# Routing and dispatch of two mixture-of-experts layers as one stage in four sets of tokens

### What does this kernel compute?

```python
xf = layernorm(x).reshape(-1, 256)               # 4096 tokens
scores = sigmoid(xf @ gate_w.T)                  # layer 1; softmax of logits in layer 2
_, topk_idx = top_k(scores + gate_bias, 2)       # 8 experts, 2 per token
w = take_along_axis(scores, topk_idx)            # layer 1: divided by their sum
for e in range(8):                               # hidden 176 in layer 1, 512 in layer 2
    out += (silu(xf @ g_e.T) * (xf @ u_e.T)) @ down_w[e].T * w_e
shared = (silu(g) * y) @ shared_dw.T             # layer 1 only, hidden 352
```

### What was edited?

Routing and dispatch become one stage without a barrier between them, and work in four sets of 8 tiles. Each expert has a region of 4096 + 128 rows in `routed_rows`, so that a token's row depends on the counts of earlier tokens alone. The counts are summed by matmuls that add into one PSUM bank (8 for the first set, 9 for each later one, in place of two for all tiles). When all sets are counted, a table `ROW_OF` of the row at which each tile begins is made, and `expert_stage` loads each tile from the row that it reads there. The zero fill is gone: the padding of the last tile of each region is written by eight DMAs from a constant. ScalarE writes the normalised tokens, with scale and bias; the logits stay in PSUM. The loops are written out, in these orders (`n` is a set, `g` a group; `hs` is zero in layer 2):

```diff
+REGION = TOKENS + P
+SETS = 4
+ST = TILES // SETS
+SGR = GROUPS // SETS
 # GpSimd
-            for n in range(TOPK):
-                wait(g, scattered, 16 * TILES * n)
-                nc.gpsimd.tensor_copy(slots, SLOT[:, n, :]).then_inc(slots_in, 1)
...
-                for t in range(TILES):
-                    g.indirect_dma_start(
...
+            def scatter(n, c):
+                g_.wait_ge(slots_in, 1 + n if c else 1)
+                g_.wait_ge(placed, n * TOPK + c + 1)
+                for t in range(n * ST, (n + 1) * ST):
+                    g_.indirect_dma_start(
...
+            g_.wait_ge(xn_ready, ST)
+            scatter(0, 0)
+            inverse_std(3)
+            scatter(1, 0)
+            second_slots(0)
+            scatter(0, 1)
+            scatter(2, 0)
+            second_slots(1)
+            scatter(1, 1)
+            scatter(3, 0)
+            second_slots(2)
+            scatter(2, 1)
+            second_slots(3)
+            scatter(3, 1)
 # VectorE
+            moments(0)
+            moments(1)
+            shift(0)
+            shift(1)
+            turned(0)
+            turned(1)
+            moments(2)
+            v.wait_ge(c_load, 144)
+            pick(0)
+            turned(2)
+            turned(3)
+            place(0)
+            shift(2)
+            moments(3)
+            weigh(0)
+            pick(1)
+            if hs:
+                gated(0)
+            turned(4)
+            turned(5)
+            place(1)
+            shift(3)
+            weigh(1)
+            pick(2)
+            if hs:
+                gated(1)
+            turned(6)
+            turned(7)
+            place(2)
+            weigh(2)
+            pick(3)
+            if hs:
+                gated(2)
+            place(3)
+            map_tiles()
+            weigh(3)
+            if hs:
+                for g in range(SETS - 1, GROUPS):
+                    gated(g)
 # TensorE
+            def count(n):
+                pe.wait_ge(picked, n + 1)
...
+                T_.matmul(out, TRI[:, :], picks, start=True, stop=False)
+                for d in range(1, ST):
+                    at = d * EXPERTS
+                    ins = T_.matmul(out[:, at:], ONES[:, :], picks[:, 0:ST * EXPERTS - at],
+                                    start=False, stop=(n == 0 and d == ST - 1))
+                if n:
+                    ins = T_.matmul(out.rearrange("p (t e) -> p t e", e=EXPERTS), ONES[:, :],
+                                    EQS[n][:, :].unsqueeze(1).to_broadcast(te), start=False,
+                                    stop=True)
+                ins.then_inc(counted, 1)
...
+            pe.wait_ge(c_load, 144)
+            turn(0)
+            route(0)
+            for n in range(1, SETS):
+                turn(n)
+                route(n)
+                count(n - 1)
+                if hs:
+                    share(n - 1)
+            count(SETS - 1)
             if hs:
+                for g in range(SETS - 1, GROUPS):
+                    share(g)
 # expert_stage, SyncE
+            def rows(t):
+                at = slice(t, t + 1) if isinstance(t, int) else bass.ds(t, 1)
+                row = sp.value_load(ROW_OF[0:1, at], min_val=0, max_val=XS_ROWS - P)
+                return xs[bass.ds(row, P), :]
             for n in range(AHEAD):
-                sp.dma_start(XG[n][:, :], xs_rounds[0, n]).then_inc(x_load[n], 16)
+                sp.dma_start(XG[n][:, :], rows(n)).then_inc(x_load[n], 16)
 # first stage, SyncE
-            for xs in routed:
-                rows = xs.rearrange("(i p r) d -> i p r d", p=P, r=2)
-                with sp.Fori(0, blocks) as i:
-                    sp.dma_start(rows[i, :, :, 0:D], EMPTY[:, :, :]).then_inc(z_fill, 16)
```

More of the change, by code:

```diff
@@ L104, in mamba_stage @@
 def mamba_stage(nc, X, x_dram, w_in, ln_w, ln_b, dt_bias, a_log, d_skip, norm_w, w_out,
-                w_fc1, b_fc1, w_fc2, b_fc2, ident_d, tri_d, mask_d, rows_d, pairs_d, side_d, keep_d,
-                fill_d, routed):
+                w_fc1, b_fc1, w_fc2, b_fc2, ident_d, tri_d, mask_d, rows_d, pairs_d, side_d,
+                keep_d):
     with ExitStack() as ctx:
@@ L849, in _ @@
                 T.transpose(put("PAD", 0)[:, 0:P], IDENT[:, :], IDENT[:, :]).then_inc(pp_full, 1)
[L851 to L995, removed]
@@ L998, in dispatch_stage, with route_stage @@
-def dispatch_stage(nc, XN, HTA, LOG, WT, EXP_OF, SHARED, gate_bias, w_sgate, w_sdown, tri_d,
-                   rev_d, tile_d, step_d, slot_d, xs, hs):
+REGION = TOKENS + P
+SPARE = EXPERTS * REGION
+SPARES = 2 * AHEAD
+XS_ROWS = SPARE + SPARES * P
+YS_ROWS = SLOTS + (EXPERTS + SPARES) * P
+SETS = 4
+ST = TILES // SETS
+SGR = GROUPS // SETS
+def route_stage(nc, X, XN, HTA, WT, EXP_OF, ROW_OF, SHARED, w_router, gate_bias, w_sgate,
+                w_sdown, consts, weight_loads, w_load, xs, hs):
@@ new lines, in route_stage @@
+        EPSC = sb("EPSC", [P, ST])
+        PAUSE = sb("PAUSE", [P, 1])
+        STAT = sb("STAT", [P, ST, 6])
+        MV = [sb(f"MV{n}", [P, ST, 2]) for n in range(SETS)]
+        VE = sb("VE", [P, ST])
+        RSTD = [sb(f"RSTD{n}", [P, ST]) for n in range(SETS)]
+        NMR = [sb(f"NMR{n}", [P, ST]) for n in range(SETS)]
+        te = [P, ST, EXPERTS]
+        SC = [sb(f"SC{n}", te) for n in range(SETS)]
+        EQ = [sb(f"EQ{n}", te) for n in range(SETS)]
+        O = [[sb(f"O{n}_{c}", te) for c in range(TOPK)] for n in range(SETS)]
@@ L1022, in dispatch_stage @@
+        EQS = [sb(f"EQS{n}", [P, EXPERTS]) for n in range(SETS + 1)]
+        SEL, HIT, T, POSF = (sb(n, te) for n in ("SEL", "HIT", "T", "POSF"))
+        M = sb("M", [P, ST])
+        R = sb("R", [P, ST])
+        PF = sb("PF", [P, ST])
+        WSUM = sb("WSUM", [P, ST])
+        CNT = sb("CNT", [P, EXPERTS])
+        TOT = sb("TOT", [P, EXPERTS])
         CMP = sb("CMP", [P, EXPERTS, TILES])
@@ L1024, in dispatch_stage @@
         CE = [sb(f"CE{n}", [P, EXPERTS]) for n in range(2)]
-        BASE = sb("BASE", [P, EXPERTS])
-        CMT = sb("CMT", [P, ETILES, EXPERTS - 1])
-        EXF = sb("EXF", [P, ETILES])
+        GAP = sb("GAP", [P, EXPERTS])
+        CMT = sb("CMT", [P, XS_TILES, EXPERTS])
+        CMG = sb("CMG", [P, XS_TILES, EXPERTS])
+        EXF = sb("EXF", [P, XS_TILES])
+        ROWF = sb("ROWF", [P, XS_TILES])
+        PADF = sb("PADF", [P, EXPERTS])
+        PAD = sb("PAD", [P, EXPERTS], I32)
         POS = sb("POS", [P, TOPK, TILES], U32)
-        SLOT = sb("SLOT", [P, TOPK, TILES], I32)
-        PC = pb("PC", [P, 2, TILES * EXPERTS])
+        PP = [pb(f"PP{n}", [P, GROUP]) for n in range(2)]
+        PR = pb("PR", [P, ST, EXPERTS])
+        PC = pb("PC", [P, ST * EXPERTS])
         HSC = [min(P, hs - P * m) for m in range(-(-hs // P))]
@@ L1039, in dispatch_stage @@
             PGT = [pb(f"PGT{n}", [P, GROUP]) for n in range(2)]
-            PP = [pb(f"PP{n}", [P, GROUP]) for n in range(2)]
         c_load = sem("c_load")
-        vec = sem("vec")
+        s_load = sem("s_load")
+        prep = sem("prep")
+        chain = sem("chain")
+        stats = sem("stats")
+        gps = sem("gps")
+        rstd = sem("rstd")
+        nmr_ready = sem("nmr_ready")
+        xn_ready = sem("xn_ready")
+        pp_full = sem("pp_full")
+        pp_read = [sem(f"pp_read{n}") for n in range(2)]
+        l_full = sem("l_full")
         scores_in = sem("scores_in")
@@ L1046, in dispatch_stage @@
         counted = sem("counted")
+        totalled = sem("totalled")
+        ranked = sem("ranked")
         placed = sem("placed")
-        scattered = sem("scattered")
         slots_in = sem("slots_in")
-        s_load = sem("s_load")
+        scattered = [sem(f"scattered{n}") for n in range(SETS)]
+        mapped = sem("mapped")
+        padded = sem("padded")
         hid_full = sem("hid_full")
@@ L1053, in dispatch_stage @@
         hs_ready = sem("hs_ready")
-        out_full = sem("out_full")
-        out_read = [sem(f"out_read{n}") for n in range(2)]
-        block = ctx.enter_context(nc.Block())
-        flat = LOG[:, :, :, :].rearrange("p g c e -> p (g c) e")
         V = nc.vector
+        plan = []
+        for n in range(SETS):
+            plan += [("T", g, k) for g in range(n * SGR, n * SGR + SGR) for k in range(KD)]
+            if hs and n:
+                plan += [("Y", n - 1, c) for c in range(GT)]
+        if hs:
+            plan += [("Y", g, c) for g in range(SETS - 1, GROUPS) for c in range(GT)]
+        seat = {name: u for u, name in enumerate(plan)}
         def over_e(t):
@@ L1064, in over_t, with tiles @@
             return t.unsqueeze(1).to_broadcast(te)
+        def tiles(n):
+            return slice(n * ST, (n + 1) * ST)
+        block = ctx.enter_context(nc.Block())
         @block.sync
         def _(sp):
-            for dst, src in ((TRI, tri_d), (REV, rev_d), (TIDX, tile_d), (STEP, step_d),
-                             (GB, gate_bias)):
-                sp.dma_start(dst[:, :], src).then_inc(c_load, 16)
```

(286 more changed lines are left out.)

197 lines of the change are left out of this document (27 added, 170 removed).

### What does the profiler show before the change?

One profiled execution on the slowest core, in us unless ns is written; L12 is line 12 of the kernel. 1 busy time (PEld: TensorE's weight loads), 2 busy tenths in 40 slices (PEclk: granted clock), 3 DMA queues, 4 the chain that ended last, 5 costly groups with the idle time before them and its releaser, 6 DMA issues. The chain is left out here.

```text
span 2924.3 us, 43074 instructions
## 1 busy us (share of the span) xinstructions
PE 2428.3 (83%) x13752; PEld 1443.3 (49%) x13753; DVE 1503.2 (51%) x3211; ACT 1151.5 (39%) x2371; POOL 772.8 (26%) x994
## 2 busy tenths in 40 slices
PE   7999999999769899605999999999996309999980
PEld 4666557665655577504543333433334305666650
DVE  4544444444551133284879899899923402222227
ACT  3333333333212112123468888788883101111112
POOL 2333223333326033323420020110203261212112
PEclk9999999999869999857999999999996559999995
DMA  8940000000212022325613223133003121111115
GB/s 220 169 22 0 0 0 0 0 0 0 60 35 97 25 90 87 99 89 120 158 59 45 36 32 46 23 45 44 3 2 131 70 90 50 45 47 44 46 43 172
DMA packets 136102, 171.63 MB, mean 59 GB/s; under 512 B 37944, under 2 KB 107928, under 8 KB 135960
## 3 DMA queue, kind: packets, MB, share of 16 engines
q1 hardware_dynamic: 122936, 134.48, 20.9%
q0 software_dynamic: 13056, 35.73, 3.4%
HBM read 92.24 MB, written 78.00 MB: 58 GB/s over the span
## 5 line engine op out<-in xcount | busy, mean ns | idle before, releaser
L1952 DVE TENSOR_REDUCE at_M<-at_MRING 128x1 f32<-128x512 f32 x1024 | 637.3, 684 | 101.1 <-PE at_MRING L2162 97.9
L2069 ACT ACTIVATE at_PB<-at_RING 128x512 f32<-128x512 f32 x1024 | 554.8, 597 | 100.5 <-PE at_RING L2174 71.6
L2190 PE MATMUL at_PO<-at_PB,at_VS 128*17 128x256 f32 x4096 | 321.7, 386 | 10.6 <-ACT at_OS L2076 10.6
L2174 PE MATMUL at_RING<-at_QS,at_KS 49*128 49x512 f32 x1024 | 276.1, 500 | 6.6 <-DMA at_QS<-shift_rows 6.6
L1319 ACT ACTIVATE ex_SG<-ex_PGA 128x176 f32<-128x176 f32 (+1 forms) x146 | 66.7, 457 | 527.8 <-PE ex_PGA L1369 527.8
L1342 DVE TENSOR_TENSOR ex_HH<-ex_SG,ex_PUP 128x176 f32<-128x176 f32 (+1 forms) x146 | 74.7, 512 | 366.0 <-PE ex_PUP L1369 366.0
L2162 PE MATMUL at_MRING<-at_KS,at_QS 48*128 48x512 f32 x1024 | 228.2, 414 | 22.3 <-DMA at_KS<-qk_rows 19.9
L1369 PE MATMUL ex_PGA<-moe_WU,ex_XT 128*128 x584 | 203.6, 472 | 18.1 <-issue 10.4
L2174 PEld LDWEIGHTS at_RING<-at_QS,at_KS 49*128 49x128 f32 x1024 | 110.2, 184 | 206.0 <-ACT at_PB L2069 164.0
L1409 PE MATMUL ex_PY<-moe_WD,ex_HT 128*128 (+1 forms) x864 | 211.2, 381 | 0.0
L1369 PE MATMUL ex_PUP<-moe_WU,ex_XT 128*128 x584 | 194.3, 456 | 0.0
(11 more groups left out here) (258 smaller groups left out, 4069.4 us busy)
## 6 DMA issues: line engine op xcount, KB each, us to landing
ex_XG<-routed_rows SPq DMA_DIRECT2D x160, 128.5 KB, 2.1
routed_rows<-mb_EMPTY SPq DMA_DIRECT2D x80, 256.0 KB, 9.0
cb_GY<-expert_rows SPq DMA_DIRECT2D x32, 512.0 KB, 5.0
at_QS<-qk_rows SPq DMA_DIRECT2D x96, 128.0 KB, 4.7
at_KS<-qk_rows SPq DMA_DIRECT2D x96, 128.0 KB, 7.5
qk_rows<-at_HI SPq DMA_DIRECT2D x16, 512.0 KB
qk_rows<-at_LO SPq DMA_DIRECT2D x16, 512.0 KB
moe_WU<-in_up SPq DMA_DIRECT2D x8, 1024.0 KB
```

What stands on the lines that cost most here:

```text
L1952: V.tensor_reduce(M2[q % 2][:, e, pair, qt, half:half + 1], MRING[u % NM][:, :], AX.X, ALU.max).then_inc(m_read, 1)
L2069: A.activation(PB[(2 * p + e) % PBUF][:, :], take("S", p, e)[:, :], ACT.Exp, scale=SCALE).then_inc(ring_read, 1)
L2174: T.matmul(put("S", p, e)[:, :], KS[rows, 2 * quad + pair, kt * P:(kt + 1) * P], QS[rows, 2 * quad + pair, g * GROUP:(g + 1) * GROUP], sta ...
L2190: ins = T.matmul(PO[32 * j:32 * j + VW, cols], VS[b][:, kt, head * VW:(head + 1) * VW], PB[(4 * step + j) % PBUF][:, cols], start=(kt == 0 ...
```

### What were the times without the change?

| what | before |
|---|---|
| time, median of 3 (lowest to highest) | 2926.35 us (2920.98 to 2926.53) |
| profiled execution: time, span | 2926.03 us, 2924.3 us |
| busy PE, DVE, ACT, POOL | 83%, 51%, 39%, 26% |
| layer 1: first DMA issue of routing | 781.70 us |
| layer 1: first DMA issue of dispatch, of the experts | 836 to 842 us (constants arrive), 999.88 us |
| layer 2: first DMA issue of routing, of dispatch, of the experts | 2239.20, 2294.56, 2411.96 us |
| granted TensorE clock 790 to 831 us, 880 to 1000 us, 2242 to 2412 us | 0.50, 1.00, 0.50 |

### What happened to the run time?

The edit saved 0.9% of the run time.

The kernel after takes 2901.22 us (median of 6 runs, 2891.1 to 2909.15) against 2926.44 us before (6 runs beside it); the ratio is 0.991, 95% interval 0.9891 to 0.9929. That is some 25 us faster; 13 were forecast.

The account below looks back on a forecast made before the run. Layer 2's dispatch was taken as bound by GpSimd's scatters, layer 1's by TensorE's shared-expert groups. From 2926 us, 22 saved, 7 lost and 2 for row numbers gave 2913 us, between 2896 and 2928.

Parts of the forecast that it names:

- Layer 2, forecast 22 us saved: Layer 2 routing and dispatch, bound by GpSimd: stage ends near 149 us instead of 172.8, 20 to 24 us saved.
- the set chain: Layer 2 routing: sets run serially through VectorE's pick, two evacuations, 7.2 us of routing matmuls and about 4 us of counting.
- The first positions: Layer 2 dispatch: the four sets' first positions estimated at 40, 66, 88 and 100 us into the stage.
- Layer 1, forecast 7 us lost: Layer 1 routing and dispatch, bound by TensorE: 225 us estimated against 218.2 before, 7 us lost.
- transposes, routing and counting of the later sets: TensorE in layer 1: two sets' routing and three countings come after the first group's start, about 38 us.
- The price used for the routing: Routing matmuls priced at 3.58 us per group, 7.2 us per set, from layer 2's trace before.
- the first group's earlier start: TensorE in layer 1: the first shared-expert group starts near 38 us into the stage rather than 71.
- the interrupted groups: Layer 1 shared groups one and four: interrupted by waits for VectorE, slower clock afterwards, 3.57 against 1.88 us for four matmuls.
- Reading row numbers: Expert stages of both layers: reading row numbers costs SyncE about 1 us at each expert start.
- The dropped fill: First stage: the zero fill ran beside it, so dropping it gives nothing.
- The strongest way to the other side: Mixed-in groups all at slower clock: layer 1 loses 35 us, layer 2 saves 10, time 2952 us; slower given 0.11.

### Why was the prediction right, and where its terms were off?

The kernel is faster, as forecast, and for the reason given: in layer 2, which has no other work for the engines, dispatch was a row of 64 scatters on GpSimd that could start only when all tokens had been counted, and a region per expert lets the first ones go while later sets are still routed. That is shown: with the scatters held until every set had its positions, and all else as after but for one small GpSimd step moved ahead, layer 2's stage took 185.6 us in place of 142.9 and the kernel 2939.48 us, slower than before. The rival reasons (one barrier and one wait for constants less, the logits left in PSUM, no fill) do not make the gain; taken together with the extra work of the sets they leave the stage 12.8 us longer than the 172.8 us before. Layer 1 owes the early scatters nothing: with all of them held, its stage took 211.3 us, against 216.1 after and 218.2 before.

**Layer 2, forecast 22 us saved, measured 29.9.** The mechanism and its order were right, the set chain (each set's positions wait for its own routing, picks and counting) was sized too long. The first positions were forecast at 40, 66, 88 and 100 us; the scatters of the first three sets came at 36.7, 61.2 and 82.5 us, and the last set's positions at 93.9. What counts is the second set, since from there GpSimd has 56 scatters nearly without a gap: 61.2 us, 73.4 us of scattering, and 8.2 us to the next stage; forecast were 66, some 74 and 9, which give 149 us and 23.8 saved. Some 2.6 us of the difference hang on the clock in one stretch. The first set's routing took 3.72 us here, at a granted clock of 0.98. In the kernel with the zero fill put back, of which layer 2 reads nothing, it took 6.83 us at 0.50: the first two sets' scatters began at 39.5 and 64.0 us, close to the forecast, and the stage took 145.5 us. Nothing in the forecast foresaw the faster stretch, so that part of the gain is luck. The saving can be counted out in another way: 34 scatters were out when the last set was placed, and 34 times 1.27 us is 43 us, the 42.7 us that holding them back cost.

Nearly every scatter holds GpSimd for 0.96 us, and 0.30 us pass to the next, whichever kernel. The Trainium skill's page "DMA: Bandwidth & Descriptors" says in its section "SWDGE vs HWDGE vs iDMA" that such DMAs are software-made: a GpSimd core computes their descriptors. The traces agree with a cost per instruction on that engine: 64 scatters took 83.1 us before, 82.3 with all held back. Dispatch by these 64 scatters therefore keeps GpSimd for some 82 us, and an earlier start hides a part of them; fewer or larger scatters were not tried.

**Layer 1, forecast 7 us lost, measured 2.1 saved.** Here the step that failed is a term of the sum: transposes, routing and counting of the later sets, put at 38 us. They took 22.4 us. The price used for the routing, 3.58 us for a group and so 7.2 us for a set, came from a stage with the granted clock at 0.50. Behind a shared group the clock was up: 4.13 us for the third set's routing at a granted clock of 0.87, 3.66 for the fourth's at 1.00. With the shared groups moved behind all sets those two took 6.84 and 6.83 us again, and layer 1's stage 236.3 us instead of 216.1. There the same transposes, routing and counting kept TensorE busy for 34.9 us, with 22.4 us of waits between them. So a shared group behind each set does two things: it fills those waits for VectorE and ScalarE, and it runs the later work in 22.1 us of busy time instead of 34.9, since the third set, the fourth set and the last counting had granted clocks of 0.76, 0.80 and 1.00 in place of 0.50 (1.00 is 2.4 GHz). The forecast had the first group's earlier start, at 38 us (measured 36.7), and its second 38 us leave no room for the waits; it left out the clock.

Of the interrupted groups the forecast had the causes right and the size too small. Beside 38 us to the first group, 38 for the later sets and 138 for the eight groups, its 225 us leave 11 for interruptions; the groups to the end of the stage took 157.1 us, 19 more than eight of 17.2. The first and the fourth took 24.0 and 24.2 us, the second and third 19.9 and 18.8. Too much by 16 us in one term and too little by 8 in the other: that layer 1 was missed by no more than 9 us is in part luck. The fourth group waited 4.58 us for VectorE, which made the tile map and then the last set's weights, and behind that took 3.73 us for four matmuls that took 1.88 at the full clock. Of the Trainium skill, the page "TensorE: Matmul & The Clock Gate" describes in "HAM oscillation — how this bites in real kernels" how waits between bursts of matmuls bring the slow clock back each time; that wait and the rate behind it agree (granted clock 1.00 before the wait, 0.50 in the four matmuls behind it). In this trace the clock fell without a wait, too: from 0.87 in the third set's routing to 0.50 in the counting right behind it.

**The small terms.** Reading row numbers was put at 1 us for each expert stage, with no row behind it. The first matmul of that stage came 0.3 and 0.8 us later after its first DMA issue than before, and the stages were 0.1 and 1.6 us longer. The dropped fill was put at nothing; put back, the kernel took 2897.93 us against 2901.22, no difference that these runs can tell. The strongest way to the other side, slow clock in all mixed groups (put at 2952 us, where its terms with the 2 us for row numbers add up to 2953), did not come: the first three groups ran at granted clocks of 0.81, 0.87 and 0.92. The two layers came out 17 us better than forecast; the first stage and attention, for which nothing was forecast, were 5.1 us longer in the profile after, and the time was 12 us below the forecast.

### What carries over to other kernels?

When a stage ends with a long row of equal instructions on one engine, ask what its first member needs: a layout that makes an address depend only on earlier data (a region per expert with slack, in place of packed rows) lets the row start early, and the later stage can find the pieces by a small table. Splitting costs something (12.8 us net here) and pays where the overlap that it opens (42.7 us here) is longer than that. Price matmuls that move next to dense work at both clocks, not at the slow one alone: the trace of before had its routing at a granted clock of 0.50 and its shared groups at 1.00, and behind such a group the moved routing ran at 0.87 and 1.00.

### What did the runs show of the hardware that was not expected?

The same 32 routing matmuls filled a stretch of 6.68 us at a granted clock of 0.50 (second set) and one of 3.51 us at 1.00 (fourth set), both without a gap on TensorE. The counting matmuls behind the third set's routing filled 3.88 us at 0.50, and the shared group behind them began with four matmuls in 3.73 us, which took 1.88 at the full clock. A full row in the busy column thus says nothing about the clock.

Nor did a shared group have to stand in front. The first set's routing, behind the same sixteen transposes, ran at either rate in two layers of the one execution of the kernel after, at granted clocks of 0.50 and 0.98:

```profile
798.67 6.83 PE L1293 MATMUL rd_PR<-rd_WR,moe_HTA 128*128 128x8 f32 x32
...
2254.57 3.72 PE L1293 MATMUL rd_PR<-rd_WR,moe_HTA 128*128 128x8 f32 x32
```

The third piece of group 0 took 3.33 us in the kernel after, 1.96 with all scatters held and 2.46 with the fill put back, three kernels with the same TensorE program; their layer 1 stages took 216.1, 211.3 and 216.4 us. What decided between the rates in these places no run shows.
